# Experts' results scattered to token order by a row number carried in each row, and a new order of the blocks' pieces

## The diff under test

The rows in `xbuf` are one float longer. The last column holds the row of `ybuf` (second copy: plus 4096) that the expert's result goes to; unused rows hold a number past the end. VectorE turns that column of a loaded tile into indices, and GpSimd scatters each tile's result to `ybuf`, which SyncE loads with two plain DMAs for each block. ScalarE makes a second copy of the tokens, so that both carry their own number. A tile's slot is loaded anew after the tile's result is written, not after it is turned. The last product, the combination and the scaling change places in each engine's step.

```diff
 # GpSimd
-            def scatter(b):  ... indirect_dma_start(xbuf, to, x_tm[:, t, :], None)
+            def scatter(b):  ... indirect_dma_start(xbuf, to, xs[:, j, t, :], None)
...
-            pool.wait_ge(y_stored, 16 * TILES)
-            gather(0)
-            gather(1)
+            for i in range(TILES):
+                pool.wait_ge(y_ready, i + 1)
+                to = bass.IndirectOffsetOnAxis(ap=goes[:, i:i + 1], axis=0)
+                pool.indirect_dma_start(ybuf, to, yb[:, i, :], None).then_inc(y_stored, 16)
             for s in range(NS + 1):
                 if s < NS:
                     both_rstds(s)
                 if s >= 1:
                     third_rstd(s - 1)
-                if s + 2 < NS:
-                    gather(s + 2)
 # SyncE
                 for k in range(AHEAD):
-                    sp.wait_ge(x_turned, it * AHEAD + k + 1)
+                    sp.wait_ge(y_ready, it * AHEAD + k + 1)
                     load_tile(it + 1, k)
-                    store_tile(it, k)
-            for k in range(AHEAD):
-                store_tile(TILES // AHEAD - 1, k)
+            sp.wait_ge(y_stored, 16 * TILES)
+            for n in range(NS):
+                if n >= 2:
+                    sp.wait_ge(added, 2 * (n - 1))
+                for j in range(2):
+                    r = j * T + n * 512
+                    sp.dma_start(yg[:, n % 2, j, :, :], ybuf[r:r + 512, :].rearrange("(t p) c -> p t c", p=P))\
+                      .then_inc(gathered[n % 2], 16)
 # ScalarE, after the two first_norm of each b
+            def second_copy(n):
+                act.wait_ge(x1_ready, n + 1)
+                act.activation(xs[:, 1, 4 * n:4 * n + 4, 0:C], xs[:, 0, 4 * n:4 * n + 4, 0:C], ACT.Copy)\
+                   .then_inc(xs_ready, 1)
 # VectorE, in each expert tile, ahead of the bias addition
+                to, at = xt[:, k, C:C + 1].bitcast(U32), bass.ds(it * AHEAD + k, 1)
+                ch.link(dve.scalar_tensor_tensor(out=beyond[:, k % 2:k % 2 + 1], in0=to, scalar=float(2 * T) - 0.5,
+                                                 in1=aside[:, at], op0=ALU.is_gt, op1=ALU.mult))
+                dve.scalar_tensor_tensor(out=goes[:, at], in0=to, scalar=1.0, in1=beyond[:, k % 2:k % 2 + 1],
+                                         op0=ALU.mult, op1=ALU.add)
 # VectorE's step: combine and its statistics first
+                if one:
+                    combine(s)
+                    norm_stats(dve, ch, yin[:, s % 2, :, :], st6d, mvd, s % 2, var1_ready)
                 if two:
                     scan(s - 1)
                 if three:
                     gate(s - 2, 0)
-                if one:
-                    combine(s)
-                if three:
                     gate(s - 2, 1)
-                if one:
-                    norm_stats(dve, ch, yin[:, s % 2, :, :], st6d, mvd, s % 2, var1_ready)
 # ScalarE's step: was silu 0-2, norms, silu 3, scan_input, second_norm, mlp_input
+                silu 0-2 (s-2), norms(s), silu 3 (s-2), scaled(s), second_norm(s-1), scan_input(s), mlp_input(s-1)
 # TensorE's step
+                if s >= 2:
+                    mlp_out(s - 2)
                 if s < NS:
                     turn_norms(s)
-                if s >= 2:
-                    mlp_out(s - 2)
```

More of the change, by code:

```diff
@@ L122, in network_kernel @@
         max_dram = nc.dram_tensor("max_dram", [NBUF, 3, HG * N], BF16, kind="Internal").ap()
-        xbuf = nc.dram_tensor("xbuf", [XROWS, C], F32, kind="Internal").ap()
+        xbuf = nc.dram_tensor("xbuf", [XROWS, C + 1], F32, kind="Internal").ap()
+        ybuf = nc.dram_tensor("ybuf", [2 * T + TILES * P, C], F32, kind="Internal").ap()
         x_tm = sb("x_tm", [P, NT, C])
@@ L137, in network_kernel @@
         iota8 = sb("iota8", [P, NE])
-        zeros = sb("zeros", [P, C])
+        zeros = sb("zeros", [P, C + 1])
+        target = sb("target", [P, 2, NT], U32)
+        aside = sb("aside", [P, TILES], U32)
         tri = sb("tri", [P, P])
@@ L178, in network_kernel @@
         wpk = sb("wpk", [P, NE, PK], at=rt)
+        xs = sb("xs", [P, 2, NT, C + 1], at=rt)
         x_n = o_all[:].rearrange("p b a t g c -> p (b a t g c)")
@@ L214, in network_kernel @@
         wst = sb("wst", [P, 4, PK], at=ex)
-        xt = sb("xt", [P, AHEAD, C], at=ex)
+        xt = sb("xt", [P, AHEAD, C + 1], at=ex)
         xT = sb("xT", [P, 2, P], at=ex)
@@ L218, in network_kernel @@
         yb = sb("yb", [P, TILES, C], at=ex)
+        goes = sb("goes", [P, TILES], U32, at=ex)
+        beyond = sb("beyond", [P, 2], at=ex)
         ex.close()
@@ L290, in network_kernel @@
             sems("st_ready exp_done av_done o_evac ring_ready ring_used maxsplit max_stored out_norm")
-        (zeros_ready, x_zeroed, moe_const, bias_added) = sems("zeros_ready x_zeroed moe_const bias_added")
+        (zeros_ready, x_zeroed, moe_const, bias_added, xs_ready) = sems("zeros_ready x_zeroed moe_const bias_added xs_ready")
         (oT_done, ocm_ready, proj_done, var_ready, rstd_ready, x1_ready, x1T_done, xc_ready, route_done) = \
@@ L322, in network_kernel @@
         xcm_loaded = [sem(f"xcm_loaded{b}") for b in range(B)]
-        parts_stored = [[sem(f"parts_stored{b}_{w}") for w in "qk"] for b in range(B)]
+        parts_stored = [sem(f"parts_stored{b}") for b in range(B)]
         maxrow_loaded = [sem(f"maxrow_loaded{i}") for i in range(NBUF)]
@@ L335, in store_parts @@
             eng.dma_start(parts_dram[w, :, b * P:(b + 1) * P, :].rearrange("s r t -> r s t"),
-                          parts[:, b % 2, w, :, :]).then_inc(parts_stored[b][w], 16)
+                          parts[:, b % 2, w, :, :]).then_inc(parts_stored[b], 16)
         def split_parts(eng, b, w, rest, done, n):
@@ L342, in split_parts @@
             if b >= 2:
-                eng.wait_ge(parts_stored[b - 2][w], 16)
+                eng.wait_ge(parts_stored[b - 2], 32)
             eng.tensor_copy(to[:, 0, :], src).then_inc(done, 1)
@@ L421, in every4, with tile_loop @@
             return row.unsqueeze(1).broadcast_to([P, 4, C])
-        def tile_loop(eng, step):
+        def tile_loop(eng, step, ch):
             for k in range(AHEAD):
@@ L430, in tile_loop @@
             with eng.Fori(0, TILES // AHEAD - 2) as it:
+                ch.loop(it, AHEAD)
                 for k in range(AHEAD):
                     step(it + 1, k)
+            ch.close(TILES // AHEAD - 2)
             for k in range(AHEAD):
@@ L498, in _ @@
                 store_parts(sp, 0, w)
-            for one in parts_stored[0]:
-                sp.wait_ge(one, 16)
+            sp.wait_ge(parts_stored[0], 32)
             sp.wait_ge(rows_filled, 3)
@@ L533, in _ @@
             for stored in parts_stored[1:]:
-                for one in stored:
-                    sp.wait_ge(one, 16)
+                sp.wait_ge(stored, 32)
             sp.wait_ge(zeros_ready, 1)
@@ L542, in clear @@
                     to = xbuf[bass.ds(g * (2 * ZERO_ROWS) + i * ZERO_ROWS, ZERO_ROWS), :]
-                    sp.dma_start(to.rearrange("(p r) c -> p r c", p=P),
-                                 zeros[:].unsqueeze(1).broadcast_to([P, ZERO_ROWS // P, C])).then_inc(x_zeroed, 16)
+                    sp.dma_start(to.rearrange("(r p) c -> p r c", p=P),
+                                 zeros[:].unsqueeze(1).broadcast_to([P, ZERO_ROWS // P, C + 1])).then_inc(x_zeroed, 16)
             def body(it, u, used, phase, nxt, aft):
@@ L571, in _, with load_tile @@
                 sp.dma_start(dst, src).then_inc(mid_loaded, 16)
-            def rows(it, k):
+            def load_tile(it, k):
                 row = sp.value_load(tab[0:1, 1, bass.ds(it * AHEAD + k, 1)], min_val=0, max_val=XROWS - P)
[L575 to L583, removed]
+                sp.dma_start(xt[:, k, :], xbuf[bass.ds(row, P), :]).then_inc(xt_loaded[k], 16)
             sp.wait_ge(tab_ready, 1)
@@ L654, in _ @@
                     split_parts(pool, b, w, res[:, 1, :], split_late, 8 * (b - 1) + 4 * w)
-            pool.memset(zeros[:], 0.0).then_inc(zeros_ready, 1)
+            ch.link(pool.memset(zeros[:], 0.0))
+            ch.link(pool.iota(zeros[:, C:C + 1].bitcast(U32), pattern=[[0, 1]], base=2 * T, channel_multiplier=1))
+            pool.nop().then_inc(zeros_ready, 1)
+            pool.iota(target[:], pattern=[[T, 2], [P, NT]], base=0, channel_multiplier=1).then_inc(moe_const, 1)
+            pool.iota(aside[:], pattern=[[P, TILES]], base=0, channel_multiplier=0).then_inc(moe_const, 1)
             ch.link(pool.memset(tri[:], 0.0))
@@ L680, in scatter @@
                 pool.wait_ge(pos_ready, b + 1)
-                pool.wait_ge(x1_ready, 2 * b + 2)
+                pool.wait_ge(xs_ready, 2 * b + 2)
                 for t in range(b * TB, (b + 1) * TB):
@@ L684, in scatter @@
                         to = bass.IndirectOffsetOnAxis(ap=pos[:, j, t:t + 1], axis=0)
-                        pool.indirect_dma_start(xbuf, to, x_tm[:, t, :], None).then_inc(x_scattered, 16)
```

(53 more changed lines are left out.)

## What the kernel has to compute

```python
x = _layernorm(x + attn(x))                     # 16 heads, 8 groups: the first 950 us
# L0_ffn: 8 experts, two for each token
top_vals, top_idx = top_k(flat_x @ W_router + b_router, 2)
for e in range(8):
    h = relu(flat_x @ W1[e] + b1[e])            # 128 -> 512
    y = h @ W2[e] + b2[e]                       # 512 -> 128
    final_output += y * router_weights[:, e]    # zero unless e was chosen
x = _layernorm(x + final_output)
# L1_attn
x = x + scan(tanh(a), rmsnorm(x, n1_w) * b) @ out_w.T + out_b
h = rmsnorm(x, n2_w)
x = x + (silu(h @ w2.T + w2_b) * (h @ w1.T + w1_b)) @ w3.T + w3_b
x = _layernorm(x)                               # then L1_ffn, two layers
```

## Where the time went without the edit

| what | value |
|---|---|
| median of 3 runs | 2371.67 us (2369.04 to 2372.07) |
| the profiled execution's own time | 2368.42 us |
| its span | 2366.6 us |
| busy: TensorE, VectorE, ScalarE, GpSimd | 1897.5, 1585.4, 1262.5, 841.1 us |
| mean granted TensorE clock | 0.898 of full speed |
| last scatter of token rows starts | 1047.62 us |
| first expert tile turned on TensorE | 1055.12 us |
| last expert result written by VectorE | 1230.74 us |
| first combination of a block on VectorE | 1247.00 us |
| last block's statistics for the next layer norm | 1451.33 us |

### Profiler output for the unedited kernel

One profiled execution on the slowest core, in us unless ns is written; L12 is line 12 of the kernel. 1 busy time (PEld: TensorE's weight loads), 2 busy tenths in 40 slices (PEclk: granted clock), 3 DMA queues, 4 the chain that ended last, 5 costly groups with the idle time before them and its releaser, 6 DMA issues.

```text
span 2366.6 us, 43939 instructions
## 1 busy us (share of the span) xinstructions
PE 1897.5 (80%) x13280; PEld 1017.5 (43%) x13280; DVE 1585.4 (67%) x3350; ACT 1262.5 (53%) x3158; POOL 841.1 (36%) x698
## 2 busy tenths in 40 slices
PE   4999899799899998618862765799997969998794
PEld 2122222222222222518761543466665636666562
DVE  4978688688688871414433556788884648888566
ACT  2067577567566777216542332577773357777521
POOL 9300000000000000650007532798992138989512
PEclk7599899899899999659995787899998979999897
DMA  4432222223132202211111002111110001111000
GB/s 114 129 56 52 45 44 44 45 44 71 40 58 52 44 24 77 75 51 52 52 52 32 26 10 83 25 28 29 29 27 10 0 14 28 27 31 27 19 0 36
DMA packets 103784, 100.76 MB, mean 43 GB/s; under 512 B 15568, under 2 KB 76752, under 8 KB 103184
## 3 DMA queue, kind: packets, MB, share of 16 engines
q1 hardware_dynamic: 97120, 85.57, 15.7%
q0 software_dynamic: 4096, 8.40, 1.2%
q10 hardware_dynamic: 2400, 4.72, 0.6%
HBM read 43.07 MB, written 38.67 MB: 35 GB/s over the span
## 4 chain that ended last, share of the span: by engine, by line
PE 45%; POOL 15%; DVE 14%; issue 12%; ACT 7%; SPq 5%; DMA 1%; DVEq 1%; POOLq 0%; ACTq 0%
PE PS L1114 10%; PE PS L1083 9%; PE PS L1101 8%; POOL rqk L750 4%; DVE mx L1450 3%; POOL qkr L756 3%; PE PS L1411 3%; SPq L574 3%; POOL xbuf L685 3%; POOL qkr L762 2%; ACT pbuf L979 2%; PE PS L1419 2%; PE PS L1283 2%; PE PS L1346 2%; PE PS L1360 1%
## 5 line engine op out<-in xcount | busy, mean ns | idle before, releaser
L812 ACT ACTIVATE probs<-PS 128x512 f32<-128x512 f32 x1024 | 534.4, 602 | 327.1 <-PE PS L1101 300.9
L1450 DVE TENSOR_REDUCE mx<-PS 128x1 f32<-128x512 f32 x1024 | 634.5, 683 | 97.4 <-PE PS L1083 97.3
L1083 PE MATMUL PS<-kst,qst 96*128 96x512 bf16 x1024 | 416.6, 409 | 59.2 <-DVE mx L1450 33.9
L1101 PE MATMUL PS<-qst,kst 99*128 99x512 bf16 x1024 | 388.8, 388 | 5.7 <-ACT probs L812 5.7
L673 POOL TENSOR_SCALAR rstd<-mv 128x4 f32<-128x4 f32 x8 | 1.8, 226 | 856.5 <-DVE mv L391 856.2
L1114 PE MATMUL PS<-probs,vaug 128*32 128x512 f32 x2048 | 276.0, 612 | 0.1
L1083 PEld LDWEIGHTS PS<-kst,qst 96*128 96x128 bf16 x1024 | 101.3, 99 | 396.9 <-DVE mx L1450 296.9
L979 ACT ACTIVATE pbuf<-PS,nb 128x128 f32<-128x128 f32 x512 | 183.5, 388 | 66.2 <-DVE nb L1773 66.2
L750 POOL TENSOR_TENSOR rqk<-rin,neghalf 128x16 f32<-128x16 f32 x64 | 208.1, 3252 | 5.4
L1323 PE MATMUL PS<-wl,hs 128*128 128x512 f32 x384 | 188.3, 628 | 9.2 <-DVE prod L1761 5.0
L762 POOL TENSOR_TENSOR qkr<-qkr,rqk 128x512 f32<-128x512 f32 x128 | 156.1, 1240 | 11.4 <-POOL qkr L756 11.4
(11 more groups left out here) (236 smaller groups left out, 3282.3 us busy)
## 6 DMA issues: line engine op xcount, KB each, us to landing
xbuf<-zeros SPq DMA_DIRECT2D x32, 640.0 KB, 4.2
veven<-vodd SPq DMA_DIRECT2D x129, 128.0 KB, 2.3
qst<-parts_dram SPq DMA_DIRECT2D x144, 64.0 KB
kst<-parts_dram SPq DMA_DIRECT2D x144, 64.0 KB
parts_dram<-parts ACTq DMA_DIRECT2D x6, 768.0 KB, 17.7
xt<-xbuf SPq DMA_DIRECT2D x72, 64.0 KB, 1.8
xbuf<-yb SPq DMA_DIRECT2D x72, 64.0 KB, 1.6
wpk<-in_moe_w SPq DMA_DIRECT2D x16, 256.0 KB, 5.1
```

The costliest lines, as they stand in the source:

```text
L812: act.activation(probs[:, kt % 2, i // 2, i % 2 * 512:i % 2 * 512 + 512], PS[:, score_bank(u, kt, i), :], ACT.Exp).then_inc(exp_done, 1)
L1083: pe.matmul(PS[:, bank, :], qst[0:ZROWS, u, h, qt * P:(qt + 1) * P], kst[0:ZROWS, u, h, half * 512:half * 512 + 512], start=True, stop=True)\
L1101: pe.matmul(PS[:, score_bank(u, kt, i), :], kst[0:SROWS, u, h, kt * P:(kt + 1) * P], qst[0:SROWS, u, h, 512 * half:512 * half + 512], star ...
L1450: dve.tensor_reduce(mx[:, i // 2, i % 2:i % 2 + 1], PS[:, bank, :], AX.X, ALU.max)\
```

## On the chip

Change in run time: -3.4%.

The changed kernel took 2288.03 us (median, 2283.10 to 2292.84), the kernel before 2370.36 us beside it: a ratio of 0.9658, 95% interval 0.9629 to 0.9686, 82 us less. The two profiled executions have spans of 2366.6 and 2291.0 us, 75.6 us apart.

| stretch | before | after | difference | forecast |
|---|---|---|---|---|
| start to the last product of attention | 932.1 | 929.0 | -3.1 | 0 |
| to the first expert result (second copy, scatter) | 128.1 | 130.3 | +2.2 | +3 |
| first to last expert result | 170.5 | 153.1 | -17.4 | -5 |
| to the first combination | 16.3 | 6.8 | -9.4 | -8 |
| the blocks: to the last block's statistics | 204.3 | 156.3 | -48.0 | -37 |

A forecast was written before the change was run, and what follows sets the result against it. The prediction took SyncE's issues to bound the expert tiles, and late norms ahead of the last gate to lengthen the blocks' steps. It summed 2371.7 - 5 - 8 - 37 + 3 to about 2325 us, range 2298 to 2348 us.

The forecast's parts named there:

- the blocks' stage: Ten steps after the first combination: combining first readies the norms, steps fall from 23.5 to 17 to 19 us, 37 us less.
- the three places: Where the gain was forecast: expert tiles 5 us less, hand-over 8 us less, the ten steps 37 us less.
- the expert tiles: The 72 tiles: SyncE's issues halve, VectorE's index operations add 0.4 us; 2.4 us a tile, 5 us less.
- attention: The part before the change, start to the last product of attention: stays as it is, 0 us.
- The hand-over: Last result to first combination: a last scatter and plain load, about 8 us, replace 16 us; 8 us less.
- The costs ahead of the tiles: Before the first expert result: ScalarE's second copy, longer rows and scattered writes, 3 us more.
- The rival forecast: Expert tiles: VectorE's operations, waits and GpSimd contention stretch a tile to 3.3 us, 60 us more, near 2385 us; slower 0.04.

## Looking back

### Why the prediction was wrong

The main cause of the 82 us is the new order of VectorE's pieces in each step of the blocks, which runs a block's combination and statistics first: with that order alone put back, the kernel took 2324.9 us instead of 2288.0 us, and the blocks' stage 194.5 us instead of 156.3 us. All three engines' orders put back gave 2327.6 us. The direction and the three places were forecast rightly. Two terms of the sum were too small, the blocks' stage by 11.0 us and the expert tiles by 12.4 us; with these alone the 2325 us would have become about 2301 us, still in the range. Some 2 us in the smaller terms, and the 1.3 us by which the kernel before was timed lower beside the changed one, lead to its lower edge. What put the time clearly under it is that attention, forecast to stay as it was, ended 7.5 us earlier in the mean of the traces.

**The blocks' stage, 37 us forecast, 48.0 us measured.** The forecast said that with the combination first, the norms would be ready when ScalarE came to them, and that a loop through the gate, the last product, the turning, the MLP input and the eight products would then set a step of 17 to 19 us. The first half of this is right in kind: VectorE stood 4.4 us ahead of the last gate before and 1.2 us now. The path is wrong. The norms were still not ready, as ScalarE waits 1.19 us for GpSimd's power in the step read, and the loop that closed runs through the last product, the sum, the next combination, GpSimd's powers, the norms and the last gate. It takes 16.9 us in that step and 17.2 us in the mean of the five long steps (23.2 us before). That this falls in the 17 to 19 us worked out along another path is luck.

The size was missed mostly elsewhere, in the filling of the pipeline. By an estimate, five long steps shortened from the forecast's 23.5 us to its middle of 18 us are 27.5 of its 37 us, and 9.5 us are left for all else; measured were 29.8 and 18.2 us. Of these 18.2 us, 16.7 us lie between the first combination and the first last product, where the forecast names only block 0's rstd. Taking the gathers from GpSimd, with the old orders, gave 4.8 us there. The orders gave the other 11.9 us, 8.7 us of them VectorE's: block 1's combination, which had stood behind block 0's scan, starts 3.9 us after block 0's and not 18.9 us.

One duration in the steps was not constant either. Before, a last product took between 4.8 and 6.4 us in six of the eight blocks, with a granted clock of 0.60 in the one read; after, seven of eight take 3.84 us, at 1.00 in the one read. Over the eight blocks the products sum to 42.3 us before and 32.3 us after, so 10.0 of the 48.0 us came as shorter products and not as shorter waits. The forecast counted 5 us more for the last product behind the gap, and does not say at what length it took the product once the gap closes.

**The expert tiles, 5 us forecast, 17.4 us measured.** That SyncE's two issues a tile set the pace was right: with nothing but the stores moved to GpSimd, the 170.5 us from first to last result became 140.9 us. What failed was the price of VectorE's two index operations. 0.4 us on top of 1.9 us of its own was taken to make VectorE the new limit at 2.4 us a tile. They take 0.16 us each, and VectorE did not become the limit: TensorE's two products hold three quarters of the chain of waits there. Without the two operations and their wait the tiles took 142.2 us, with them 153.1 us, so they cost 10.9 us, 0.15 us a tile. TensorE was idle for 8.3 us of the tiles with them and for 2.8 us without; the other half of the difference lies in its busy time, and how it comes about is not shown. A tile takes 2.16 us (153.1 over 71). The starting point was off as well: the 2.47 us a tile of the three rows read is the pace of one stretch, and the mean over all tiles was already 2.40 us (170.5 over 71), so that 2.4 us a tile would have been no gain at all.

**The hand-over, 8 us forecast, 9.4 us measured**, was right: a last scatter of 2.2 us and a plain load of 3.4 us replace the drained stores and eight gathers of 1.25 us. **The costs ahead of the tiles, 3 us forecast, 2.2 us measured**, were about right too; how they divide between the second copy and the longer rows is not shown.

**Not foreseen: the two parts need each other.** The new orders alone saved 31.7 us and everything else alone 39.8 us, 71.5 us together, where the whole change saved 82.3 us. The kernel before was timed anew beside each; by the ratios the sum falls short by 8 us and by the times by 11 us. In the traces 10.1 us of it lie in the blocks' stage: 33.4 and 4.5 us alone, 48.0 us together. With the new orders but the gathers still on GpSimd, the norm of block 1 ran 28.3 us after the first combination instead of 13.7 us, since its combination waited for its own gathers and its rstd then stood behind eight more.

**The rival forecast**, VectorE's added operations and contention with GpSimd stretching a tile to 3.3 us, did not come: the tile shrank, and indirect scatters in place of plain stores made 1.3 us in all. Its 2385 us do not follow from its own terms either: 60 us more than the tiles of before, with the other terms kept, give about 2390 us.

**Left open:** why attention, a term that the forecast put at nothing, ends earlier. Its last product stands at 932.1, 934.0 and 935.0 us in the traces of the three kernels without the new buffers, and between 921.7 and 929.2 us in the five with them, 7.5 us earlier in the mean. The pair of traces that the stages above are cut from shows only 3.1 us of it, so the rest of the 82.3 us between the medians is likely in part this. Two things differ there: the clears of the expert buffer write their rows in another order and with one float more (SyncE issues one in a median of 445 ns, not 578 ns), and pairs of semaphores were merged. Neither was tried alone.

### What to carry to other kernels

In a software pipeline with a fixed order on each engine, look for a piece that is ready early and stands late: here 4.0 us of VectorE's work (combination and statistics), moved ahead of the scan and the gates, shortened the long steps from 22.8 to 17.2 us in the mean, because ScalarE had the last silu behind the norms that this work feeds. Count the filling of the pipeline too, not only its steady steps: a third of the stage's gain lay there. When a gap on TensorE closes, the work behind it can get shorter as well: here the last product took 3.84 us in seven of eight blocks, where it had taken 4.8 to 6.4 us in six of eight. And count the issues of a DMA-issuing engine as work: two issues a tile of about 1.2 us each (half of the 2.47 us from one tile to the next, register work included) were the limit, and moving one to an idle engine took 29.6 us off 72 tiles.

### What the runs showed of the hardware

TensorE's granted clock moved within a step of the blocks. Before, ahead of a last product, 1.12 us of work in 7.5 us went with 0.66, and the product at 0.60, mostly at the lower of the two levels (1.2 and 2.4 GHz), took 6.3 us; just before that gap the clock had been at 1.00, for 8.5 us of work between 1330.5 and 1340.2 us. In the changed kernel a gap of 2.4 us left the clock at 1.00 and the product at 3.84 us. The Trainium skill, "TensorE: Matmul & The Clock Gate", section "What's actually happening", says that the gate sets its ratio by how busy the array has lately been; the trace agrees for these two, 0.60 behind the nearly idle stretch and 1.00 behind the short one. The length of the gap alone does not tell the outcome: in the changed kernel the second block's product, behind a gap of 2.45 us, ran at 0.69 and took 5.42 us, and in the kernel before with only the new orders two gaps of 3.62 us had products of 3.84 and 5.47 us behind them. What tells these apart is not shown.

An operation of VectorE on one element in each partition took 0.16 us. The Trainium skill, "VectorE: DVE Perf Modes", section "The TRN2 errata — SBUF-src ops pay a fixed extra latency per instruction", tells of a fixed cost for each instruction, about 150 cycles where it was measured, which at that page's 0.96 GHz is an estimate of 156 ns; the 159 and 160 ns of these two operations agree with that.

GpSimd's indirect scatters took 0.96 us each for the token rows and a median of 1.17 us in the expert tiles. The last three, behind VectorE's last copy of an expert's weights, took 0.95 to 0.96 us again, which points to these copies; no run left them out. The scatters never held the tiles: GpSimd stood waiting for results for 80.4 us in that stage.
